# Indices stored with their frame's offset and loaded unchecked, and both branches normalised on VectorE

**Profile.** How to read it: one execution, slowest core, us unless ns; L and a number is a source line. 1 busy time by engine, 2 the same in 40 slices (tenths; PEclk the granted TensorE clock), 3 DMA queues, 4 the chain that set the end, 5 groups by cost and what they waited for, 6 DMA issues and landing times. The chain is left out here.

```text
span 3928.5 us, 61178 instructions
## 1 busy us (share of the span) xinstructions
PE 3340.9 (85%) x13160; PEld 1656.3 (42%) x13160; DVE 2681.5 (68%) x3996; ACT 1577.1 (40%) x2291; POOL 1945.5 (50%) x4691
## 2 busy tenths in 40 slices
PE   6888888888888988989888888888889888798876
PEld 3444444444443444444444444444444444344433
DVE  4776776757767676677766767667676766767663
ACT  2543434434444344344344344344443443434440
POOL 4555454454545546455455554545455454554632
PEclk9989999999999999999999999999999999999988
DMA  4124243342333333343332433423334333334236
GB/s 135 71 78 140 84 148 115 108 148 100 124 115 132 124 124 124 100 146 126 124 124 99 148 112 111 148 100 124 115 119 137 112 112 115 133 123 139 93 105 188
DMA packets 233682, 473.64 MB, mean 121 GB/s; under 512 B 18753, under 2 KB 215681, under 8 KB 216641
## 3 DMA queue, kind: packets, MB, share of 16 engines
q1 hardware_dynamic: 233280, 469.23, 35.7%
HBM read 314.25 MB, written 154.93 MB: 119 GB/s over the span
## 5 line engine op out<-in xcount | busy, mean ns | idle before, releaser
L1032 POOL COPY G<-PD 128x2 f32 x2048 | 720.5, 412 | 456.3 <-issue 336.5
L445 PE MATMUL PS<-FU,W 128*128 128x392 f32 x1536 | 658.4, 572 | 335.3 <-POOL FU L1048 180.6
L1048 POOL TENSOR_TENSOR FU<-FU,Z 128x2 f32 x2048 | 517.4, 293 | 503.0 <-issue 485.0
L1232 DVE SCALAR_TENSOR_TENSOR XC<-PS,VP,XC 128x784 f32<-128x784 f32 x384 | 385.8, 1028 | 450.9 <-PE PS L449 437.4
L398 PE MATMUL PS<-XA,WD 128*128 128x392 f32 x1536 | 570.8, 523 | 25.3 <-issue 24.4
L998 POOL TENSOR_TENSOR SQ<-SQ 64x392 f32<-64x392 f32 x256 | 278.0, 1086 | 625.6 <-ACT SQ L812 545.4
L445 PEld LDWEIGHTS PS<-FU,W 128*128 128x128 f32 x1536 | 316.9, 218 | 640.8 <-issue 274.6
L1196 DVE SCALAR_TENSOR_TENSOR CVB<-PHB,VA,CVB 128x826 f32<-128x826 f32 x512 | 551.5, 1077 | 36.6 <-issue 30.5
L398 PEld LDWEIGHTS PS<-XA,WD 128*128 128x128 f32 x1536 | 302.2, 201 | 278.0 <-issue 100.9
L480 PE MATMUL PS<-TV,W1P 128*128 128x392 f32 x768 | 328.0, 552 | 77.9 <-ACT TV L816 53.1
L822 ACT ACTIVATE H<-PS,VP 128x784 f32<-128x784 f32 x192 | 175.6, 915 | 508.1 <-PE PS L482 508.1
(11 more groups left out here) (199 smaller groups left out, 4676.3 us busy)
## 6 DMA issues: line engine op xcount, KB each, us to landing
XA<-xp SPq DMA_DIRECT2D x128, 1176.0 KB, 6.5
XC<-xp SPq DMA_DIRECT2D x384, 392.0 KB, 3.7
out<-XC SPq DMA_DIRECT2D x384, 392.0 KB, 3.5
W<-w SPq DMA_DIRECT2D x1, 1056.0 KB, 5.9
W<-w SPq DMA_DIRECT2D x2, 528.0 KB, 8.4
XA<-xcls SPq DMA_DIRECT2D x1, 768.0 KB, 6.2
outcls<-XA SPq DMA_DIRECT2D x1, 768.0 KB, 3.3
WD<-wdown SPq DMA_DIRECT2D x1, 576.0 KB, 3.8
```

What stands on the lines that cost most here:

```text
L445: mm(PS[:, bank + p, 0:PT], UP[:, 0, 128 * m:128 * m + 128], FU[:, par(k), p, :], start=True, stop=False)
L1032: last = nc.gpsimd.tensor_copy(G[:, :, col:col + 1], src[:, :, ds(token + f * HW, 1)])
L1048: last = tt(at, at, Z[:, :, col:col + 1], ALU.add)
L1232: stt(out=XC[:, slot, :, :], in0=banks(bank, 2), scalar=VP[:, KH + m:KH + m + 1], in1=XC[:, slot, :, :], op0=ALU.add, op1=ALU.add).then_in ...
```

**Old kernel.**

| | before |
|---|---|
| time, median of 3 runs | 3935.39 us (3935.36 to 3949.85) |
| profiled execution, time and span | 3930.37 us, 3928.5 us |
| PE busy | 3340.9 us (85%) |
| DVE busy | 2681.5 us (68%) |
| POOL busy | 1945.5 us (50%) |
| ACT busy | 1577.1 us (40%) |
| mean granted TensorE clock | 0.938 |

**Computes.**

```python
ph = jnp.einsum('btnc,ac->btna', patch, down_w) + down_b
delta = ph[:, 1:] - ph[:, :-1]                      # 0 for the first frame
loc = conv3x3_depthwise(ph); loc = gelu(loc) @ lpw;  local = _ln(loc)
tr = gelu(conv_time(delta)) @ tpw; tr = mlp(tr);     transition = _ln(tr)
_, idx = lax.top_k(jnp.abs(delta).mean(-1), 8)      # 8 patches of each frame
anchor = (ph + delta)[bi, ti, idx]
anchor_tok = attention_over_time(anchor)
anchor_map = _ln(zeros_like(ph).at[bi, ti, idx].add(anchor_tok))
gw = softmax(gate_mlp(mean(abs(delta)), mean(anchor_tok)))
fused = gw[0] * local + gw[1] * transition + gw[2] * anchor_map
patch_out = patch + fused @ up_w.T + up_b
cls_out = cls_tok + fused.mean(2) @ cls_w.T + cls_b
```

**Modification.** The top 8's indices are stored with their frame's offset (0 or 196) already added, as a per-partition constant in OFFS. GpSimd loads them without a run-time bounds check and uses them without an addition. The transition branch's multiplication by RY goes from GpSimd to VectorE, where three instructions now take both branches. With norm_transition go its semaphores; the order that it gave between a scatter and the next sums is now a wait on `scattered`.

```diff
+        OFFS = sb("OFFS", [128, 1])
...
-                act.wait_ge((normed, normed_trans)[branch], n + 1)
+                act.wait_ge(normed, n + 1)
...
-                act.wait_ge(normed_trans, k + 2)
+                act.wait_ge(normed, k + 2)
...
-            def sum_abs(q):
+            def sum_abs(q, behind_scatter):
                 pool.wait_ge(gathered, q)
+                if behind_scatter:
+                    pool.wait_ge(scattered, q - QB)
...
-            def norm_transition(n, j):
-                pool.wait_ge(newton_c, 2 * n + 4)
-                pool.wait_ge(sq_summed, 2 * n + 2)
-                at = NRM[:, 1, j, 0:2, :]
-                tt(at, at, RY[:, 1, :, :], ALU.mult).then_inc(normed_big, 1)
-                pool.wait_ge(normed_big, n + 1)
-                for p in range(2):
-                    at = NRM[HALF[p], 1, j, 2, :]
-                    last = tt(at, at, RY[HALF[p], 1, p, :], ALU.mult)
-                last.then_inc(normed_trans, 1)
...
-                        min_val=0, max_val=HW - 1)[1]
+                        min_val=0, max_val=PT - 1,
+                        skip_runtime_bounds_check_because="an index of the 8 largest of 196 values, plus 0 or 196")[1]
...
-                        last = nc.gpsimd.tensor_copy(G[:, :, col:col + 1], src[:, :, ds(token + f * HW, 1)])
+                        last = nc.gpsimd.tensor_copy(G[:, :, col:col + 1], src[:, :, ds(token, 1)])
...
-                        at = place[:, :, ds(token + f * HW, 1)]
+                        at = place[:, :, ds(token, 1)]
...
+            for i in range(4):
+                v.memset(OFFS[QUAD * i:QUAD * (i + 1)], float(HW * (i % 2)))
...
-            def norm_local(n, j):
-                dve.wait_ge(newton_c, 2 * n + 3)
-                at = NRM[:, 0, j, 0:2, :]
-                tt(at, at, RY[:, 0, :, :], ALU.mult)
+            def norm_both(n, j):
+                dve.wait_ge(newton_c, 2 * n + 4)
+                at = NRM[:, :, j, 0:2, :].rearrange("p b t n -> p b (t n)")
+                tt(at, at, RY[:].rearrange("p b t n -> p b (t n)"), ALU.mult)
                 for p in range(2):
-                    at = NRM[HALF[p], 0, j, 2, :]
-                    last = tt(at, at, RY[HALF[p], 0, p, :], ALU.mult)
+                    at = NRM[HALF[p], :, j, 2, :]
+                    last = tt(at, at, RY[HALF[p], :, p, :], ALU.mult)
                 last.then_inc(normed, 1)
...
-                v.tensor_copy(IDX[:, q & (2 * QB - 1), :], IDN[:]).then_inc(topk_step, 1)
+                ts(IDX[:, q & (2 * QB - 1), :], IDN[:], OFFS[:], None, ALU.add).then_inc(topk_step, 1)
```

More of the change, by code:

```diff
@@ L219, in build @@
         normed = sem("normed")
-        normed_trans = sem("normed_trans")
-        normed_big = sem("normed_big")
         weighted = sem("weighted")
@@ L979, in _ @@
             pool.memset(DLB[:, T + 1, :], 0.0).then_inc(consts_set, 1)
-            pool.sem_inc(normed_trans, 1)
             pool.wait_ge(consts_set, CONSTS)
-            def sum_abs(q):
+            def sum_abs(q, behind_scatter):
                 pool.wait_ge(gathered, q)
+                if behind_scatter:
+                    pool.wait_ge(scattered, q - QB)
                 pool.wait_ge(abs_ready, 2 * q + 2)
@@ L1046, in scatter, with step @@
                         col = column(p, f, j, r)
-                        at = place[:, :, ds(token + f * HW, 1)]
+                        at = place[:, :, ds(token, 1)]
                         last = tt(at, at, Z[:, :, col:col + 1], ALU.add)
                 last.then_inc(scattered, 1)
-            def step(b, j, with_stats=True, with_fuse=True, with_local=True):
+            def step(b, j, with_fuse=True, with_local=True):
                 q = number(b, j)
-                if with_stats:
-                    norm_transition(q - 2, back(b, j, 2)[1])
-                sum_abs(q)
+                sum_abs(q, with_fuse)
                 if with_local:
@@ L1067, in step, with chain_step @@
                     scatter(*back(b, j, 4))
-            def chain_step(b, with_a=True):
+            def chain_step(b, with_scatter=True, with_a=True):
                 q = number(b, 0)
-                norm_transition(q - 2, 2)
                 if with_a:
-                    sum_abs(q)
+                    sum_abs(q, with_scatter)
+                elif with_scatter:
+                    pool.wait_ge(scattered, q - QB)
                 sum_squares(q - 1, 0)
@@ L1081, in chain_step @@
                 scatter(b - 1, 0)
[L1083 to L1087, removed]
+            step(0, 0, False, False)
+            for j in range(1, QB):
+                step(0, j, False)
+            chain_step(1, False)
             with pool.Fori(2, B) as b:
@@ L1093, in _ @@
                 step(B - 1, j)
-            chain_step(B, False)
-            norm_transition(NQ - 1, QB - 1)
-            pool.wait_ge(normed_trans, NQ + 1)
+            chain_step(B, True, False)
             for j in range(1, QB):
@@ L1366, in step @@
                     newton(q - 2, 1, 6)
-                    norm_local(q - 2, back(b, j, 2)[1])
+                    norm_both(q - 2, back(b, j, 2)[1])
                 delta(q, j)
@@ L1410, in chain_step @@
                 take_turned(c)
-                norm_local(q - 2, 2)
+                norm_both(q - 2, 2)
                 tconv(n, at, 0, with_a)
@@ L1450, in _ @@
             newton(NQ - 1, 1, 6)
-            norm_local(NQ - 1, QB - 1)
+            norm_both(NQ - 1, QB - 1)
             for j in range(QB):
```

**Predicted.** TensorE was taken to bound the kernel, waiting mainly for GpSimd's scatter. Savings of 140, 30 and 45 us less losses of 30 and 30 us gave -155 us, so 3,780 us, range 3,700 to 3,870 us.

**After the run.** The edit saved 5.3% of the run time.

The kernel takes 3730.14 us after the change (median of 4 runs, 3727.81 to 3732.28) against 3935.38 us before (median of 4): a ratio of 0.9471, 95% interval 0.9447 to 0.9496, or 205 us less. The forecast was 3,780 us in a range of 3,700 to 3,870 us.

What follows compares the result with a forecast made beforehand.

Steps and rivals of the forecast that it cites:

- The bound: Whole kernel: TensorE, busy 85% of the span, carries the end; its largest wait is 180.6 us for GpSimd's scatter.
- One order on GpSimd: GpSimd does sums, gather and scatter in one order, so any time saved on the gather moves the scatter too.
- Register work paces the gather and the scatter: On GpSimd, register work, not arithmetic, paces both; dropping checks and additions saves 6 to 9 us a step.
- The half about issue time: GpSimd's 336.5 and 485.0 us at issue: a third to a half goes, 3 to 5 us each from gather and scatter.
- The half about the copies: GpSimd's two-column copies average 412 ns against 293 for adds of the same shape, taken as a sign of register work.
- 16 additions: Offset additions in each of gather and scatter, counted with 32 index checks as GpSimd work that the change drops.
- 140 us of the scatter's wait, 30 us of the statistics': TensorE's waits for GpSimd: about 140 of 180.6 us go at the up projection, some 30 of 57.5 us at the statistics.
- 45 us of TensorE's own time: Eight matmuls after a scatter wait took 5.17 against 2.80 us; some 1.5 us for 34 waits returns about 45 us.
- A loss of 30 us in the attention steps: In 16 attention steps DVE's added product precedes the temporal taps, whose GELU already holds TensorE 53.1 us: about 30 us lost.
- A loss of 30 us in residuals that come later: Another 30 us lost for residuals that arrive later on DVE.
- the sum of -155 us: Whole kernel: -140 - 30 - 45 + 30 + 30 = -155 us.

**Why the prediction was right, and where its sum was not.**

The main cause of the 205 us is the run-time check of the indices. With the checks dropped alone the kernel took 3660.7 us, 275 us less than before; with everything but that it took 3916.6 us. The check is two instructions an index on GpSimd, 8,192 in all, and it made the scatter late, for which TensorE's up projection waited. The rest of the change loses: the stored offset changes nothing, and the product moved to VectorE takes back about 70 us of what the checks give (3730.1 against 3660.7 us).

Point by point:

- **The bound.** The forecast said that TensorE carries the end and that its largest wait is for GpSimd's scatter. It held: with the checks dropped alone that wait fell from 180.6 to 17.5 us, and with the whole change to 78.7 us.
- **One order on GpSimd, so that any time saved on the gather moves the scatter too.** For TensorE this hardly counted. With the checks put back on the gather's indices alone the kernel took only 18 us more than after the change, and the wait for the scatter was shorter, 50.9 against 78.7 us. What the gather's checks lengthen is the statistics' wait, 67.8 against 15.1 us.
- **Register work paces the gather and the scatter.** The half about issue time held: ahead of both it fell from 821.5 to 324.8 us, about 8 us a step, where 6 to 9 were estimated. That is 60% of it, where a third to a half was said, and unevenly: 1.5 us a step ahead of the gather and 6.3 us ahead of the scatter, where 3 to 5 us were said of each. (Another 119.6 us ahead of the gather, which the trace puts down to VectorE, went as well.) The half about the copies failed. They were read as slowed by register arithmetic, 412 ns against 293 for adds; after the change, with no checks left, they still average 399 ns. The trace points to VectorE, though no run took its work away there: in the kernel with only the checks dropped 24 copies took 13.71 us beside a row of convolution taps, and 8 copies 1.02 us ahead of it. The "16 additions" of the offset were no instructions at all; with the checks kept and the product on VectorE, the stored offset and the addition at use took 3916.55 and 3916.52 us.
- **140 us of the scatter's wait, 30 us of the statistics'.** Measured: 102 and 42 us. With the checks dropped alone the scatter's wait fell by 163 us; 61 us of that came back with the product on VectorE.
- **45 us of TensorE's own time.** The forecast was that a matmul behind a wait for the scatter runs slow, 1.5 us for each of 34 waits (which makes 51, not 45), and that this time comes back with the wait. TensorE's busy time fell by 48 us, and the mean granted clock rose from 0.938 to 0.958. But the number came out by another way, which was luck: the up projection's matmuls, which stand behind those waits, gave back only 13 us (658.4 against 645.1), since 30 waits were left and eight matmuls behind one still took 4.54 us. The down projection's gave 22 us (570.8 against 549.0), the statistics' 9 us (197.1 against 187.7).
- **A loss of 30 us in the attention steps, before the temporal taps.** This step failed: TensorE's wait for the taps' GELU was 53.1 us before and 53.9 us after.
- **A loss of 30 us in residuals that come later.** Measured: TensorE's two waits of the up projection for VectorE were 88.0 and 66.7 us before and are 78.5 and 82.1 us after, 6 us more together.

So the sum of -155 us came out 50 us short. The failed step in the account is the price of the product on VectorE. It was counted as VectorE's own time, 60 us in two places that show only 7; it costs through another engine. The product reads SBUF at the time at which GpSimd makes the last adds of the scatter, and those adds take 7.39 us with both branches multiplied beside them against 5.19 us with one. In the kernel with only the checks dropped, where GpSimd keeps the transition's product:

```profile
1907.34 5.19 POOL L1049 TENSOR_TENSOR FU<-FU,Z 128x2 f32 x16 [0.18 <-POOL FU L1049]
1907.93 0.97 DVE L1212 TENSOR_TENSOR NRM<-NRM,RY 128x784 f32<-128x784 f32 x1
1908.81 1.13 DVE L1215 TENSOR_TENSOR NRM<-NRM,RY 64x392 f32<-64x392 f32 x2
1912.66 2.90 PE L445 MATMUL PS<-FU,W 128*128 128x392 f32 x8 [0.74 <-POOL FU L1049]
```

Here TensorE waits 0.74 us and its eight matmuls take 2.90 us. In the kernel after it waits 2.50 us and they take 4.54 us: the lower clock adds 1.6 us to the 1.8 us of the wait. Over the whole span the up projection's group (busy us, mean ns, idle time before it and what ended it) shows both, in the kernel before, after, with only the checks dropped, and with VectorE's product of the transition branch by a constant:

```profile
L445 PE MATMUL PS<-FU,W 128*128 128x392 f32 x1536 | 658.4, 572 | 335.3 <-POOL FU L1048 180.6 <-DVE XC L1232 88.0 <-DVE SQ L1203 66.7
L444 PE MATMUL PS<-FU,W 128*128 128x392 f32 x1536 | 645.1, 562 | 241.0 <-DVE SQ L1191 82.1 <-POOL FU L1038 78.7 <-DVE XC L1220 78.5
L445 PE MATMUL PS<-FU,W 128*128 128x392 f32 x1536 | 609.4, 536 | 196.9 <-DVE XC L1233 98.8 <-DVE SQ L1204 78.8 <-POOL FU L1049 17.5
L444 PE MATMUL PS<-FU,W 128*128 128x392 f32 x1536 | 595.3, 524 | 206.9 <-DVE SQ L1191 84.5 <-DVE XC L1225 77.3 <-POOL FU L1038 42.9
```

Against the kernel with only the checks dropped, the whole change has 61 us more of the scatter's wait, 36 us more in these matmuls, and 20 us less of the wait for the residual sums.

Two runs bear the collision out. With the product by a constant, in the same place but reading one tensor (which leaves that branch unnormalised), the kernel took 3638.6 us, 91.5 us less than after the change: 36 us of it are the scatter's wait and 50 us these matmuls. The last adds took 6.08 us. With the product of both branches placed behind the first residual sum the adds took 3.49 us and TensorE no longer waited for the scatter, though the kernel took 3842.5 us: in that place the product and GpSimd's sum of absolute values stretched each other, and TensorE's wait for the residual sums grew from 78.5 to 222.6 us.

The Trainium skill's page "SBUF — State Buffer", under "SBUF: two separate sides", says that VectorE's instructions with two SBUF inputs and a GpSimd instruction that reads SBUF contend for one pair of ports, which one of them holds for a whole instruction. The traces agree in direction, 7.39 us with both products beside the adds against 3.49 us with none for the same 16 adds. That the second tensor read is all of it is not shown: the product by a constant still held the adds up, 6.08 us against 5.19 us with only the local product beside them.

Why the unchecked kernel with the constant product is 22 us faster than the one with GpSimd's product was not tried. The traces leave a candidate: with GpSimd's product VectorE's small frame differences take 1,018 ns each, with none on GpSimd 360 ns.

The gain was 50 us larger than forecast because the checks were worth 275 us alone where the sum gave 215 us, while the loss came to 70 us where it gave 60. That 60 and 70 us lie so close is luck, as the 60 us were sought in other places. The move alone, with the checks in place, was 19 us faster than before: there, in the step read, the product stretches a group of eight adds in the middle of the scatter, from 2.43 to 4.05 us, but the issue time behind that group shrinks from 1.59 to 0.18 us and takes most of it up. With the checks gone the last 16 adds follow within 0.2 us of the group ahead of them, so there is no such gap, and the price appears.

**What to carry to other kernels.**

A check on an index that is loaded into a register is work in the engine's queue: look for it as "issue" time, multiply it by the indices of a step, and ask who waits at the end of that queue. Such issue time can also hide a collision that shows once it is gone. When work moves from GpSimd to VectorE, its price is not only VectorE's time: see what GpSimd does at the moment at which it will run, above all where both read SBUF and TensorE waits for GpSimd. Try the parts of a change one at a time; here one part alone beat the whole by 69 us.

**What the runs showed of the hardware.**

- **GpSimd gives way to a dense stream on VectorE.** In the kernel with only the checks dropped, the first 8 copies of the gather take 1.02 us while VectorE sums FU over its columns, reading one tensor; the other 24 take 13.71 us beside convolution taps that read two tensors in SBUF back to back. The taps beside them take 1.07 and 0.63 us, which are their means over the whole run (1,071 and 635 ns):

```profile
1884.02 0.96 DVE L1238 TENSOR_REDUCE FSB<-FU 128x784 f32 x1
1884.15 1.02 POOL L1033 COPY G<-PD 128x2 f32 x8 [1.24 <-issue]
1885.73 13.71 POOL L1033 COPY G<-PD 128x2 f32 x24 [0.56 <-issue]
...
1893.96 1.07 DVE L1197 SCALAR_TENSOR_TENSOR CVB<-PHB,VA,CVB 128x826 f32<-128x826 f32 x1
1894.95 0.63 DVE L1197 SCALAR_TENSOR_TENSOR CVS<-PHS,VA,CVS 128x406 f32<-128x406 f32 x1
```

- **Behind a wait of 2.5 us TensorE's clock was lower, behind one of 1.2 us it was not.** In the kernel after, the granted clock is 1.00 (2.4 GHz) ahead of the 2.50 us wait and 0.62 on average over the 4.5 us behind it, part of it at the lower level of 1.2 GHz; over the next 3.6 us it is 1.00 again. Behind a wait of 1.19 us, in the kernel with VectorE's product by a constant, it stays at 1.00 (last line). Over the whole traces, 28 of the 30 waits for the scatter in the kernel after, 2.1 to 3.0 us long, were followed by eight matmuls of 4.3 to 4.6 us, two of 2.63 us by eight of 2.90 us; in the kernel with the constant, 29 of 30 waits, 0.5 to 1.8 us long, were followed by eight of 2.90 us, and the one of 2.05 us by eight of 4.59 us. Stretches (the first three of the kernel after; columns: stretch, us, busy us of each engine, granted clock, share of the DMA engines, GB/s):

```profile
1934.00:1938.00 4.00, 4.00 (x24) 1.59 (x25) 3.95 (x4) 2.28 (x5) 4.00 (x5) 1.00 0.00 0
1941.20:1945.70 4.50, 4.47 (x8) 2.21 (x8) 0.00 (x0) 2.64 (x8) 1.62 (x2) 0.62 1.01 429
1945.70:1949.30 3.60, 3.60 (x15) 1.94 (x15) 2.50 (x4) 0.00 (x0) 0.40 (x1) 1.00 0.26 102
...
1897.70:1900.60 2.90, 2.87 (x10) 1.48 (x10) 0.64 (x2) 2.10 (x6) 0.00 (x0) 1.00 0.90 324
```
